# Reordering the attention of the first team of four sequences, and norming two sequences ahead, in a fused attention and FFN kernel

**Profiler page.** One profiled execution on the slowest core, in us unless ns is written; L12 is line 12 of the kernel. 1 busy time (PEld: TensorE's weight loads), 2 busy tenths in 40 slices (PEclk: granted clock), 3 DMA queues, 4 the chain that ended last, 5 costly groups with the idle time before them and its releaser, 6 DMA issues.

```text
span 428.9 us, 8868 instructions
## 1 busy us (share of the span) xinstructions
PE 392.3 (91%) x3190; PEld 280.3 (65%) x3190; DVE 294.1 (69%) x1069; ACT 202.1 (47%) x677; POOL 160.1 (37%) x186
## 2 busy tenths in 40 slices
PE   8468866999999889989999999999999999999996
PEld 3244433478776555668877667678866766788884
DVE  5877745688978777979845886799747584562112
ACT  1625666276665547633373663733385361333000
POOL 5472111161946466515213745607024621010330
PEclk9758967999999999999999999999999999999999
DMA  6993000214204120133500132133610000220001
GB/s 194 290 385 131 18 21 6 98 61 150 98 2 139 50 72 2 42 90 110 169 29 18 57 116 71 57 117 99 199 51 2 27 25 26 75 98 2 24 24 49
DMA packets 33467, 35.28 MB, mean 82 GB/s; under 512 B 3216, under 2 KB 26896, under 8 KB 33296
## 3 DMA queue, kind: packets, MB, share of 16 engines
q1 hardware_dynamic: 32704, 34.62, 25.0%
q10 hardware_dynamic: 720, 0.10, 0.1%
HBM read 30.52 MB, written 4.19 MB: 81 GB/s over the span
## 4 chain that ended last, share of the span: by engine, by line
PE 55%; DVE 15%; ACT 11%; POOL 10%; issue 7%; DMA 1%; ACTq 0%; POOLq 0%; DVEq 0%
PE ps L928 22%; PE ps L951 13%; ACT probs_even L487 7%; PE ps L898 7%; PE ps L891 6%; POOL qk_sin L364 4%; DVE probs_t L632 2%; POOL qk_roped L376 2%; POOL qk_roped L372 2%; PE ps L875 2%; PE ps L863 2%; DVE w_lo L691 2%; DVE probs_even L622 1%; DVE w_lo L676 1%; DVE x_normed L670 1%
## 5 line engine op out<-in xcount | busy, mean ns | idle before, releaser
L951 PE MATMUL ps<-w_hi,hidden 128*128 128x512 f32 x256 | 108.2, 423 | 0.4 <-issue 0.4
L928 PE MATMUL ps<-x_t,w_hi 128*128 128x512 f32 x256 | 100.5, 392 | 1.4 <-ACT x_t L493 1.4
L951 PE MATMUL ps<-w_lo,hidden 128*128 128x512 f32 x256 | 100.2, 391 | 0.0
L928 PE MATMUL ps<-x_t,w_lo 128*128 128x512 f32 x256 | 99.7, 390 | 0.0
L487 ACT ACTIVATE probs_even<-probs_even,minus_max 128x128 f32<-128x128 f32 x224 | 86.6, 389 | 18.1 <-DVE minus_max L622 18.1
L401 POOL CAST hidden<-hidden 128x512 fp32r<-128x512 f16 x64 | 44.9, 714 | 91.8 <-ACT hidden L501 56.3
L501 ACT ACTIVATE hidden<-ps,bias 128x512 f16<-128x512 f32 x64 | 44.0, 688 | 70.4 <-PE ps L928 70.4
L898 PE MATMUL ps<-w_out,mixed_t 128*128 128x512 f32 x128 | 62.6, 635 | 3.1 <-DVE mixed_t L643 3.1
L951 PEld LDWEIGHTS ps<-w_hi,hidden 128*128 128x128 f32 x256 | 48.4, 189 | 15.7 <-issue 6.0
L676 DVE TENSOR_TENSOR w_lo<-w_raw,w_hi 128x512 fp32r<-128x512 f32 x64 | 53.2, 833 | 6.1 <-ACT w_hi L516 4.4
L928 PEld LDWEIGHTS ps<-x_t,w_hi 128*128 128x128 f32 x256 | 48.0, 188 | 12.5 <-ACT x_t L493 1.7
(11 more groups left out here) (70 smaller groups left out, 458.2 us busy)
## 6 DMA issues: line engine op xcount, KB each, us to landing
w_raw<-in_w_t SPq DMA_DIRECT2D x40, 512.0 KB, 4.0
x_ring<-in_x SPq DMA_DIRECT2D x16, 256.0 KB, 2.8
out<-x_ring SPq DMA_DIRECT2D x16, 256.0 KB, 2.0
ctx_ring<-in_ctx SPq DMA_DIRECT2D x16, 64.0 KB, 2.5
w_out<-in_w_out_t SPq DMA_DIRECT2D x1, 1024.0 KB, 10.7
keys_ring<-in_ctx SPq DMA_DIRECT2D x16, 64.0 KB, 2.0
keys_ring<-in_ctx SPq DMA_DIRECT2D x16, 48.0 KB, 1.8
keys_ring<-in_ctx SPq DMA_DIRECT2D x16, 32.0 KB, 2.2
```

Source lines behind the costliest of these rows:

```text
L928: last = nc.tensor.matmul(ps[:, FFN + f % 2, :], half[:, f % W0_RING, k, :], x_t[:, k, :], start=(k == 0 and half is w0_hi), stop=(k == KC ...
L951: last = nc.tensor.matmul(ps[:, FFN + t % 2, :], hidden[:, c % HIDDEN_RING, f % CHUNK, :], half[:, f * D:(f + 1) * D], start=(f == 0 and h ...
```

**Timings so far.**

- time, median of three: 434.08 us
- the profiled execution: 430.71 us, span 428.9 us
- PE busy: 392.3 us (91%)
- DVE, ACT, POOL busy: 294.1, 202.1, 160.1 us
- busy of PE between 10 and 40 us: 18.2 of 30 us, granted clock 0.78, 0.50, 0.70 in its thirds
- busy of PE, 200 to 260 us: 59.2 of 60 us, granted clock 1.00
- first matmul of up(0) begins: 83.90 us

**Reference program.**

```python
# x (16, 128, 512), ctx (16, 128, 128)
q = rms_norm(layernorm(x), q_norm_w); k = rms_norm(ctx, k_norm_w); v = ctx
q, k = q * cos + rotate_half(q) * sin, k * cos + rotate_half(k) * sin
attn = softmax(where(causal, q @ k.T / sqrt(32), -1e30))
x = x + tanh(g_xattn) * ((attn @ v) @ w_out.T)
X = layernorm(x).astype(float16)
D = gelu(X.astype(float32) @ W0.T + bias0).astype(float16)
E = (D.astype(float32) @ W1.T + bias1).astype(float16)
x = x + tanh(g_ffn) * E
```

**Change tried.** ScalarE casts W1 behind the exponentials of team 0 instead of between them; its copy of the third transposed queries and keys comes after the first exponentials of f = 1. VectorE makes the sine table and the sines of sequence 0, takes the reciprocal ahead of the last transposition of the probabilities, and masks sequence 1 between the transpositions of sequence 0. In later periods it takes the moments of f+2 ahead of the division and norms f+2 behind it, where it had normed f+1 in the midst of the masks. TensorE transposes x2 ahead of the projection, computes the scores of f+2 behind the values of f, has other numbers of warming matmuls (now reading rope_cos), and waits for fewer semaphores. The query weight is loaded by ScalarE's queue, the gates by SyncE's. VectorE's list between the last first_period and up(0) stays as it was.

```diff
@@ -40,7 +40,7 @@
 MASKED = -1e30
-WARM_UP = 9
+WARM_UP = 7
@@ -64,9 +64,9 @@
-UNITS_IN = {4: (0, 5, 5, 1, 1), 5: (1, 3, 0, 1, 0), 6: (1, 3, 0, 1, 0), 7: (1, 3, 0, 1, 0), 8: (1, 3, 0, 1, 0),
-            9: (2, 4, 1, 1, 1), 10: (1, 4, 1, 1, 1), 11: (1, 4, 1, 1, 1), 12: (1, 4, 1, 1, 0),
-            13: (2, 4, 1, 1, 1), 14: (1, 5, 1, 1, 1), 15: (1, 4, 1, 2, 0)}
+UNITS_IN = {4: (0, 5, 5, 2, 0), 5: (1, 3, 0, 1, 0), 6: (1, 3, 0, 1, 0), 7: (1, 3, 0, 1, 0), 8: (1, 3, 0, 1, 0),
+            9: (2, 4, 1, 2, 0), 10: (1, 4, 1, 2, 0), 11: (1, 4, 1, 2, 0), 12: (1, 4, 1, 1, 0),
+            13: (2, 4, 1, 2, 0), 14: (1, 5, 1, 2, 0), 15: (1, 4, 1, 2, 0)}
@@ -285,7 +285,6 @@
             load_ctx(0)
-            sp.dma_start(norm_w[:, 0:D], q_norm_w.partition_broadcast(P)).then_inc(const_landed, 16)
             load_x(1)
@@ -297,6 +296,8 @@
             load_keys(2)
+            sp.dma_start(gates[:, 0:1], g_xattn.partition_broadcast(P)).then_inc(gates_landed, 16)
+            sp.dma_start(gates[:, 1:2], g_ffn.partition_broadcast(P)).then_inc(gates_landed, 16)
             load_w0(1)
@@ -358,9 +359,9 @@
-            def rope_sines(halves_made):
+            def rope_sines():
                 halves, table, turned = halves_of(qk_normed[:, :]), halves_of(rope_sin[:, :]), halves_of(qk_sin[:, :])
-                for s in halves_made:
+                for s in range(2):
                     nc.gpsimd.tensor_tensor(turned[:, :, s, :], halves[:, :, 1 - s, :], table[:, :, s, :], ALU.mult)\
@@ -371,13 +372,14 @@
                         .then_inc(rope_products, 1)
-                rope_sines((0, 1))
+                rope_sines()
                 pool.wait_ge(rope_products, 3 * c + 3)
                 pool.wait_ge(inverted, f + 1)
+                pool.wait_ge(keys_landed[f % KEYS_RING], 16 * BLOCKS * (f // KEYS_RING + 1))
                 if f:
@@ -410,10 +412,9 @@
                     x2_inverse_root(f - 1)
-                unpack_hidden(team, refills[2:3])
                 if up_behind(f) is None and f + 2 < SEQS:
                     inverse_roots(f + 2)
-                unpack_hidden(team, refills[3:])
+                unpack_hidden(team, refills[2:])
@@ -428,17 +429,6 @@
             inverse_roots(0)
-            pool.wait_ge(const_landed, 64)
-            rs, w3 = halves_of(rope_sin[:, :]), halves_of(norm_w[:, :])
-            s3 = sin[:, :].rearrange("p (s d) -> p s d", s=2).unsqueeze(1)
-            for s in range(2):
-                nc.gpsimd.tensor_tensor(rs[:, :, s, :], w3[:, :, 1 - s, :],
-                                        s3[:, :, s, :].to_broadcast([P, QK // HD, HALF]), ALU.mult)\
-                    .then_inc(rope_sin_made, 1)
-            pool.wait_ge(normed, 2)
-            pool.wait_ge(rope_sin_made, 2)
-            pool.wait_ge(rope_cos_made, 1)
-            rope_sines((1,))
             inverse_roots(1)
@@ -515,20 +505,22 @@
+            act.dma_start(norm_w[:, 0:D], q_norm_w.partition_broadcast(P)).then_inc(const_landed, 16)
+            act.dma_start(norm_w[:, D:QK], k_norm_w.partition_broadcast(P)).then_inc(const_landed, 16)
             act.dma_start(cos[:, :], cos_in).then_inc(const_landed, 16)
-            act.dma_start(norm_w[:, D:QK], k_norm_w.partition_broadcast(P)).then_inc(const_landed, 16)
             act.dma_start(sin[:, :], sin_in).then_inc(const_landed, 16)
-            act.dma_start(gates[:, 0:1], g_xattn.partition_broadcast(P)).then_inc(gates_landed, 16)
-            act.dma_start(gates[:, 1:2], g_ffn.partition_broadcast(P)).then_inc(gates_landed, 16)
-            act.wait_ge(gates_landed, 32)
-            nc.scalar.activation(tanh_gates[:, :], gates[:, :], ACT.Tanh).then_inc(gates_made, 1)
+            act.wait_ge(const_made, 1)
+            nc.scalar.activation(wait_slots[:, 7:8], minus_half[:, 0:1], ACT.Exp)
             copy_qk(0)
             exponentials(0, (3,))
-            copy_qk(2)
+            act.wait_ge(gates_landed, 32)
+            nc.scalar.activation(tanh_gates[:, :], gates[:, :], ACT.Tanh).then_inc(gates_made, 1)
             for f in range(1, TILES):
                 exponentials(f, (0,))
+                if f == 1:
+                    copy_qk(2)
                 copy_inv(f - 1)
@@ -536,23 +528,23 @@
                     copy_qk(f + 2)
-                split_w1_hi(f - 1)
             split_w0_hi(0)
             load_gelu()
+            split_w1_hi(0)
             copy_x2_t(TILES - 2)
-            split_w1_hi(TILES - 1)
-            split_w1_hi(TILES)
+            for n in range(1, 4):
+                split_w1_hi(n)
             copy_x2_t(TILES - 1)
                     split_w0_hi(i + W0_RING)
-                if i in (2, 8, 10):
-                    split_w1_hi(TILES + 1 + (2, 8, 10).index(i))
+                if i in (2, 7, 9, 11):
+                    split_w1_hi(4 + (2, 7, 9, 11).index(i))
                 if i == EARLY_TRANSPOSE:
@@ -704,6 +696,8 @@
                 divide(f - 1)
+                if f == 1:
+                    normalise(3)
                 turn_probs(f, (0,))
@@ -712,8 +706,8 @@
                 add_attention(f - 1)
+                invert(f)
                 turn_probs(f, (3,))
-                invert(f)
                 sum_x2(f - 1)
@@ -723,23 +717,24 @@
                 else:
-                    mask_and_max(f, (0, 1))
-                    if f + 1 < SEQS:
-                        normalise(f + 1)
-                    mask_and_max(f, (2, 3))
+                    mask_and_max(f, range(GROUPS))
                 if f in FINISHED_IN:
                     finish_tile(FINISHED_IN[f])
-                turn_probs(f, range(GROUPS))
+                turn_probs(f, (0, 1, 2))
                 invert(f)
+                turn_probs(f, (3,))
                 if f > TILES:
                     variance_x2(f - 1)
+                ahead = up_behind(f) is None and f + 2 < SEQS
+                if ahead:
+                    moments(f + 2)
                 divide(f)
                     normalise_x2(f - 1)
-                if up_behind(f) is None and f + 2 < SEQS:
-                    moments(f + 2)
+                if ahead:
+                    normalise(f + 2)
@@ -749,10 +744,16 @@
             dve.wait_ge(rope_cos_made, 1)
+            rs, w3 = halves_of(rope_sin[:, :]), halves_of(norm_w[:, :])
+            s3 = sin[:, :].rearrange("p (s d) -> p s d", s=2).unsqueeze(1)
+            for s in range(2):
+                nc.vector.tensor_tensor(rs[:, :, s, :], w3[:, :, 1 - s, :], s3[:, :, s, :].to_broadcast([P, n, HALF]),
+                                        ALU.mult).then_inc(rope_sin_made, 1)
             rope_cosine(0)
             dve.wait_ge(rope_sin_made, 2)
-            nc.vector.tensor_tensor(halves_of(qk_sin[:, :])[:, :, 0, :], halves_of(qk_normed[:, :])[:, :, 1, :],
-                                    halves_of(rope_sin[:, :])[:, :, 0, :], ALU.mult).then_inc(rope_products, 1)
+            for s in range(2):
+                nc.vector.tensor_tensor(halves_of(qk_sin[:, :])[:, :, s, :], halves_of(qk_normed[:, :])[:, :, 1 - s, :],
+                                        rs[:, :, s, :], ALU.mult).then_inc(rope_products, 1)
             dve.wait_ge(rope_products, 3)
@@ -763,14 +764,16 @@
             turn_probs(0, (0,))
+            mask_and_max(1, (0,))
             normalise(2)
-            turn_probs(0, (1, 2))
+            turn_probs(0, (1,))
+            mask_and_max(1, (1,))
+            turn_probs(0, (2,))
+            mask_and_max(1, (2,))
+            invert(0)
+            turn_probs(0, (3,))
+            mask_and_max(1, (3,))
             moments(3)
-            mask_and_max(1, (0,))
-            turn_probs(0, (3,))
-            invert(0)
-            mask_and_max(1, (1, 2, 3))
-            normalise(3)
             dve.wait_ge(gates_made, 1)
@@ -841,19 +844,18 @@
                     pe.wait_ge(x2_copied, f - 2)
+                if f >= TILES:
+                    pe.wait_ge(residual_added, max(f - 1, TILES))
                 for n in range(PER_GROUP):
                 last.then_inc(q_transposed, 1)
-                if f >= TILES:
-                    pe.wait_ge(residual_added, max(f - 1, TILES))
                 nc.tensor.transpose(ps[:, key_bank(f), 0:P], qk_roped[:, f % 2, D:QK], ident[:, :])\
             def scores(f):
-                pe.wait_ge(q_copied, f + 1)
                 pe.wait_ge(k_copied, f + 1)
-                if f:
+                if 0 < f < TILES:
                     pe.wait_ge(masked, HEADS * f)
@@ -866,10 +868,10 @@
                 pe.wait_ge(inv_widened, f + 1)
-                if f:
-                    pe.wait_ge(residual_added, f)
                 if TILES <= f < SEQS - 1:
                     pe.wait_ge(k_copied, f + 2)
+                elif f:
+                    pe.wait_ge(residual_added, f)
                 for n in range(PER_GROUP):
@@ -878,13 +880,14 @@
                 pe.wait_ge(probs_turned, GROUPS * (f + 1))
-                pe.wait_ge(keys_landed[u], 16 * BLOCKS * (f // KEYS_RING + 1))
```

(28 more changed lines are left out.)

**Estimate beforehand.** It took two stretches to matter: the first four sequences' attention, where TensorE waits in turn for other engines, and later periods, where its queue is nearly full. Sum: 434.1 - 5.5 + 5 - 2.5 = 431 us, range 424 to 437.

**After the run.** The kernel now needs 4.6% more time.

The changed kernel takes 453.13 us (median of four, 451.83 to 455.07) against 433.27 us (median of four, 431.23 to 435.27): the ratio is 1.0462, 95% interval 1.0398 to 1.0527. It is 20 us slower, where 431 us was forecast. The profiled execution took 452.95 us, its span is 451.2 us. An execution more than 1.5% above the fastest of its kernel is left out of the ratios, which happens in the last experiment alone.

What follows compares the result with a forecast made beforehand.

Steps and rivals of the forecast that it cites:

- 5 to 6 us gained by the start of the fourth sequence's values: First four sequences' attention: earlier x2 transposition, three casts of 1.05 us moved away and faster projections gain 5 to 6 us.
- The gain on the clock: First four sequences: with two to four warming matmuls a period, projections of 5.1 to 5.4 us come nearer to 3.7 us.
- 2.5 us later at division 3: Behind the fourth values: division 3 waits for moved casts and a W1 remainder, so it comes 2.5 us later.
- 4 us at the residual addition: Fourth residual addition: two further casts wait for the x2 copy behind projection 3, 0.9 + 2.1 + 1.1 = 4 us.
- less some 2 us: Taken off the 4 us at the residual addition: some 2 us that shorter waits and the clock may return.
- 4.2 + 1.1: Ahead of division 3: casts and Gelu table end 4.2 us after the inverse sums' copy, plus about 1.1 us of remainder.
- I take back 2.5 us: Later periods: early norms of f+2 let GpSimd rotate at once; of waits of 2.4 and 1.6 us, 2.5 us return.
- The way named as strongest: W1 casts hold division 3 and residual addition 6.5 us, half clock, early gain only 2 us: 438 us; slower overall 0.20.

Runs made afterwards that it cites:

- the last experiment: Kernel before the change with only the wait for the residual addition moved ahead of the queries' transposition: median 444.67 us, ratio 1.0138 over the two lowest runs.

**Why the prediction was wrong.**

The forecast was 431 us with a range to 437; the kernel took 453.1 us. The main cause is that in three places an engine's list was reordered so that the path waits behind work it doesn't need, and that TensorE's clock fell behind these waits. The three are the W1 casts behind the exponentials, the scores of f+2 behind the values of f, and the wait for the residual addition ahead of the queries' transposition. With these put back and all the rest of the change kept, the kernel took 422.6 us: the three cost 30.5 us, and the rest of the change gains about 11 us over the kernel before (which part of the rest, no run shows).

**The first team's attention: "5 to 6 us gained by the start of the fourth sequence's values".** It started 5.1 us later. The step that failed is the list of what was moved: it left out that TensorE now computes the scores of f+2 behind the values of f, while VectorE still masks two groups of f+2 ahead of dividing f (f is the sequence in hand). Division, and the projection behind it, therefore waited for the scores (1.17 us) and eight masks; TensorE's wait ahead of the projection of the first sequence rose from 0.8 to 2.65 us. With only the scores put back the fourth sequence's values began 5.15 us earlier and the kernel took 442.4 us.

That explains the loss but not the missing gain: with the scores put back these values began at 70.94 us, as before the change (70.98). The gain on the clock was right in its mechanism: with all three put back every projection takes 3.65 to 3.70 us instead of up to 5.4, and from the first projection to the fourth values the kernel takes 31.9 us instead of 35.0. What the forecast left out is the time ahead of the first projection, which then begins 3.3 us later than before. VectorE now masks a group of the second sequence before it norms the third (in the changed kernel the norm comes at 24.09 instead of 21.30 us), and the third queries are transposed 2.8 us later; this is read from the traces, no run puts it back alone. Nor were the warming matmuls a free gain: with the three put back and half of these matmuls two projections took 5.2 us, and the FFN began at the same time within 0.2 us.

**The W1 casts: 2.5 us later at division 3, 4 us at the residual addition, "less some 2 us".** The mechanism was forecast rightly. Division 3 began 5.2 us behind the end of the inverse sums' copy, where 4.2 + 1.1 had been worked out (less the 2.5 us of before that makes 2.8, not 2.5), and the residual addition 4.1 us behind its projection. The deduction was the error: nothing was given back, and the clock took more. The stretch from the fourth values to the FFN took 20.2 us instead of 12.9, 7.3 us more, and the first eight FFN matmuls ran at half clock as well (3.4 us instead of 1.9). With the casts alone put back the stretch took 10.5 us and the kernel 443.7 us. 10.5 us is also less than the 12.9 of before, because values and projection run at full clock (1.34 and 3.70 us instead of 2.38 and 5.10).

**The later periods: "I take back 2.5 us".** Here the forecast gave back part of TensorE's waits for GpSimd, as the norms are made earlier. These waits did vanish, and the term is nearly right for the norms: with the moved wait put back, four periods from the fifth sequence's values to the second FFN product took 59.2 us against 62.0 before, 2.8 us less. What failed is the step from "these waits vanish" to "the path gets shorter". The change also moved the wait for the residual addition ahead of the queries' transposition, so TensorE stood 1.0 us for VectorE and 0.8 us for the keys' copy, 1.9 us a period where it had been 1.3. That stretch took 70.8 us. With this wait alone put back the kernel took 440.4 us, 12.8 us less, the largest of the three; about 8 of the 11.6 us gained in that stretch are the granted clock, which had been 0.79 and 0.76 from 170 to 210 us and was 1.00 again. The old kernel with this wait moved, and nothing else, took 439 to 446 us against 435.1, and its trace shows low clock in these periods too. How often the clock falls varies: with the scores alone put back the waits in the later periods stayed, yet the clock fell in one period instead of three, and 7 us of time went with that.

The granted clock was 0.50, its 1.2 GHz level, from 190 to 195 us, behind waits of 1.02 and 0.84 us. Between 135 and 210 us no single wait was longer than 1.1 us. The Trainium skill, "TensorE: Matmul & The Clock Gate", section "A second HAM failure mode: psum-queue depth-cycling", says of a bf16 kernel that short idle times between groups of matmuls, if frequent enough, let the clock swing between its two levels. The trace agrees, with a share of 0.76 to 0.79 over 40 us; the kernel before, with up to 0.7 and 0.6 us in each period, stayed at 1.00.

**The other side.** The way named as strongest, the casts holding the path for their full 6.5 us, was a real one and cost more than that, 9.4 us, with the fall to half clock that it named; but it was priced at 438 us, and it was one of three. No rival was given for a wait that moves together with the one that disappears, and none for the clock in the later periods. The range ended at 437 because in the sum the clock entered only as a gain.

**What to carry to other kernels.**

When an instruction is moved in one engine's list, read the lists of the engines that wait for it up to the next instruction on the path: what stands in front of that one now waits too. A semaphore wait that is merged or moved one instruction ahead is a change of the schedule; ahead of the earlier of two transpositions it cost 12.8 us in the changed kernel and some 6 us in the old one. And a gap added in front of TensorE is to be priced with the matmuls behind it at half clock as well: in the changed kernel that came to more than twice the idle time itself.

**What the runs showed of the hardware.**

With idle times of 1.0 and 0.8 us in each period of about 15 us the granted clock fell in three of the changed kernel's periods (171 to 178, 188 to 195 and 205 to 212 us); with 0.5 and 0.5 us, or up to 0.7 and 0.6 us, it did not. At the same idle times of 1.0 and 0.8 us it fell in three periods as well with the casts alone put back (0.83 over 60 us), but in one with the scores alone put back (0.91 over 20 us), where the stretch took 7 us less. The stretch began at 142, 131 and 135 us in these three, so an earlier start doesn't explain it, and what else decides it stays open. A projection of eight recorded matmuls takes 3.65 to 3.70 us at full clock and 5.1 to 6.6 us at a mixed one, over all traces here; it never takes the double, so the clock is back before it ends.
